# Norms of queries and keys in four 32-column matmuls, spread by way of DRAM; a new order of the layers' work; the means' scaling folded into the centring

## Chip, cores and metric

The kernel runs on all 8 cores of one Trainium2 chip. Each core computes one half of one batch element (640 of 1024 positions, with a halo that it recomputes), and nothing passes between cores. The metric is the device time of a run in microseconds (us), which is that of the slowest of the eight cores. The three runs shown of the kernel before took 927.53, 939.16 and 921.25 us, with a median of 927.53.

## What is computed

The reference adds to x two branches that both start from a layer norm of x: one plain causal attention with 16 heads of 8 channels, and a stack of six layers, each of them a local attention with 16 heads of 64 channels and a feed-forward part. What matters here, cut from it:

```
xn = layernorm(x)
x  = x + attn(xn) + layers(xn)
# one of the six layers:
q, k = l2norm(q) * qs, l2norm(k) * ksc          # norm over the 64 channels of a head
q, k = rotary(q) * scale, rotary(k) / scale
out  = softmax(mask(8 * q k^T)) v @ Wo           # windows of 32, each with the one before
x    = x + out
x    = x + (a * gelu(gate)) @ W2                 # a, gate = layernorm(shift(x)) @ W1 + b1
```

## The kernel before

The program is two stages, one after the other. Every engine has its own instruction stream, written by hand in the order in which the `for` loops of its block emit it, and waits on semaphores.

**The first attention** (`branch_a`) starts with the layer norm: VectorE (DVE) sums each token's 128 channels into `mean` (L317), scales the sums by 1/128 (L319), subtracts them (L321), squares (L323) and sums (L325); ScalarE (ACT) takes the inverse root; DVE scales; TensorE (PE) turns the tokens, and only then can the projections begin. Meanwhile GpSimd (POOL) clears buffers with memsets: `qs` (L290, 10240 bf16 columns), `ks` (L291, 16384 bf16 columns), then `vs` (L292, f32).

**The layers** (`branch_b`) run in slots. A slot `s` takes up one pair of heads of one chunk of 320 positions: 6 layers x 2 chunks x 8 pairs are 96 units, and in slot `s` unit `s` is projected (`project_qk`, `take_k`, `square_qk`, `take_q`), unit `s-1` normalised, unit `s-2` scored and put through the softmax, unit `s-3` turned and multiplied by its values, unit `s-4` projected out. Slots 3 to 7 of each eight also carry the feed-forward part of the chunk before (`mid_stream`, `mean` in slot 3, `centre`, `variance` in 4, `gain`, `pregate` in 5, `gates`, `upper`, `hidden` in 6, `down`, `next_stream` in 7). All engines pass the slots in the same order, so the time of the stage is 96 slots and a tail of 8.

The path of the norms of unit `u`, which the change touches:

- PE `sum_squares` (L1168): two matmuls of 320 columns against `headsum` put the sums of squares into bank `pk`, each head's sum repeated in 32 rows;
- ACT `logarithm` (L1037) and `invert` (L1043) make `rinvc` (128 x 320) from it, in the same slot;
- SyncE (SP) `spread` (L724): four transfers SBUF to SBUF lay `rinvc` out as `rinv` (128 x 2 x 320), at the end of the slot;
- DVE `normalise` (L881), in the next slot, multiplies the rotated q and k by it; PE `score` (L1177, L1184) uses them one slot later still.

SP also issues `swap` (L715, two transfers), which exchanges the channels of each rotary pair of raw q and k as soon as `take_q` has them; DVE's `rotate(u, 1)` (L872, out `swp`) waits for it as the last step of DVE's slot, and POOL's `add_rotated` (L815) adds the two halves. SP's queue is worked off strictly in order: a wait holds everything behind it. The other transfers there are the layouts of values (`lay_...`), and the loads of weights (`load_raw`, `load_out`, `load_ffn`).

Of the kernel before, what the change touches and what calls it, by code (L numbers as in the profile page):

```python
# [17 lines left out]
P = 128  # L18
# [15 lines left out]
NJ = 3  # L34
# [31 lines left out]
CONSTS = 2 * P + QB + 2 * KB  # L66
# [12 lines left out]
AHEAD = 12  # L79
TURNED = GROUP * W // P  # L80
# [65 lines left out]
def branch_a(nc, x, wA, cA, cA_misc, part_scr, m_scr, xnt, oa, load_next, turned_den, inv_den, den_scr):  # L146


    with ExitStack() as ctx:
# [164 lines left out]
        def _(dve):  # L314
# [8 lines left out]
            nc.vector.tensor_tensor(sq[:, :, :], xc[:, :, :], xc[:, :, :], ALU.mult).then_inc(ln, 1)  # L323
            dve.wait_ge(ln, 4)
# [69 lines left out]
        def _(act):  # L394
# [3 lines left out]
            act.wait_ge(ln, 5)  # L398
# [160 lines left out]
def branch_b(nc, first, w_qk, w_v, w_o, w_1, w_2, xnt, oa, turned_den, inv_den, den_scr, out):  # L559
# [10 lines left out]
    with ExitStack() as ctx:  # L570
# [7 lines left out]
        headsum = consts[:, 2 * P:2 * P + QB]  # L578
        cmask = consts[:, 2 * P + QB:CONSTS].rearrange("p (m n) -> p m n", m=2)
# [14 lines left out]
        lnss, rinvc, rinv = sb("lnss", [P, CH]), sb("rinvc", [P, 2, CH]), sb("rinv", [P, 2, 2, CH])  # L594
# [22 lines left out]
        summed, ln_done, rinvc_ready = sem("summed"), sem("ln_done"), sem("rinvc_ready")  # L617
# [74 lines left out]
        def _(sp):  # L692
# [75 lines left out]
            for s in range(NU):  # L768
                f, at = s // NP, s % NP
                for k in splits_of(s - 2, RING) if s > 1 else ():  # L770
                    load_raw(k)
                swap(s)
                if at in (2, 6):
                    lay_across(f, at // 4)
                if at in (1, 5):
                    lay_within(f, at // 4)
                l, at = s // (C * NP) + 1, s % (C * NP) - NP
                last_denominators(s)
                spread(s)
                if f % C and at in (0, 3):  # L780
                    lay_halo(f, at // 3)
# [7 lines left out]

            for c in range(C):  # L790
# [666 lines left out]
```

## Time and profile before

| | |
|---|---|
| time of the profiled execution | 927.03 us |
| span of its slowest core (core 5), first to last instruction | 925.5 us |
| spans of the other cores | 902.8 to 914.5 us |
| busy of core 5: PE, DVE, ACT, POOL | 769.3, 624.1, 585.2, 358.0 us |
| first matmul of the first attention | 29.7 us |
| first matmul of the layers | 256.3 us |
| mean granted TensorE clock | 0.943 |

Busy times are unions of an engine's instructions. Waiting, and the issuing of DMAs by SP, are not counted as busy. The page has no mean over slots; the views that follow were taken of the slowest core, except where another is named.

### The profile page before, as it was taken

Reading aid. Unit: us, or ns where it says so; the run is one execution under the profiler, and the core shown is the slowest. Engines: PE = TensorE matmul, PEld = TensorE weight load, DVE = VectorE, ACT = ScalarE, POOL = GpSimd, SP = SyncE. Lnnn points to the kernel's source line nnn. Section 1 sums busy time; section 2 is a strip of 40 time slices with the busy share of each in tenths; the row PEclk is TensorE's granted clock in tenths of the full one; section 3 lists DMA queues with packets and bytes.
Section 4 is the critical chain, followed back from the end, with each engine's and each line's share of the span. In section 5 each row is a group of like instructions: output and inputs, shape, how many; then the busy total and the mean of one; then the engine's idle time right before and its main releaser. Section 6 shows DMA issues by size and latency. Waiting matters only on the chain.

```text
span 925.5 us, 32130 instructions; the slowest of 8 cores (902.8 to 925.5 us)
## 1 busy us (share of the span) xinstructions
PE 769.3 (83%) x11036; PEld 460.9 (50%) x11036; DVE 624.1 (67%) x993; ACT 585.2 (63%) x1231; POOL 358.0 (39%) x328
## 2 busy tenths in 40 slices
PE   0526889897678989999999988989899989999984
PEld 0300223232245656666666656666566656666652
DVE  7547747671167767877777777777677767777752
ACT  0120456556667767777878677777877778777832
POOL 9200213122254545445443445425354344534320
PEclk9955799999979989999999999999999999999996
DMA  3054202020046564545654465545654365544410
GB/s 91 7 102 58 69 2 75 3 68 17 1 141 182 152 180 133 153 124 163 196 146 131 127 181 157 148 122 156 178 158 129 105 174 159 143 133 126 135 45 14
DMA packets 80277, 105.99 MB, mean 115 GB/s; under 512 B 14040, under 2 KB 55912, under 8 KB 79864
## 3 DMA queue, kind: packets, MB, share of 16 engines
q1 hardware_dynamic: 80120, 103.93, 40.8%
q8 instruction: 94, 1.54, 0.7%
q14 instruction: 63, 0.52, 0.2%
HBM read 24.32 MB, written 1.71 MB: 28 GB/s over the span
## 4 chain that ended last, share of the span: by engine, by line
PE 33%; SPq 13%; issue 8%; DVE 8%; DMA 6%; ACT 4%; POOL 1%; DVEq 0%; ACTq 0%; POOLq 0%
SPq L724 6%; PE pqk L1160 5%; DMA swp<-raw 5%; PE pqk L1168 4%; PE pout L1230 4%; PE py L1240 4%; PE pscore L1184 3%; PE pqk L1248 3%; SPq L715 2%; PE pturn L1200 2%; PE px L1263 1%; DVE rot L872 1%; DVE xa L935 1%; PE pturn L1263 1%; DMA rinv<-rinvc 1%
## 5 line engine op out<-in xcount | busy, mean ns | idle before, releaser
L819 POOL TENSOR_TENSOR prob<-prob,rec 128x320 f32<-128x320 f32 x96 | 92.1, 960 | 287.9 <-DVE rec L904 283.3
L815 POOL TENSOR_TENSOR rot<-rot,swp 128x640 f32<-128x640 f32 x96 | 154.2, 1607 | 51.2 <-DVE swp L872 51.2
L429 ACT ACTIVATE a_work<-a_pS 128x640 f32<-128x640 f32 x128 | 88.3, 704 | 105.9 <-PE a_pS L481 103.8
L872 DVE TENSOR_TENSOR rot<-raw,table 128x640 f32<-128x640 f32 x96 | 116.8, 1216 | 8.3 <-ACT raw L1032 7.9
L872 DVE TENSOR_TENSOR swp<-swp,table 128x640 f32<-128x640 f32 x96 | 82.5, 860 | 54.0 <-DMA swp<-raw 53.5
L1055 ACT ACTIVATE probt<-pturn 128x384 f32<-128x384 f32 x96 | 47.2, 492 | 96.6 <-PE pturn L1200 96.4
L376 DVE TENSOR_REDUCE a_halfmax<-a_pG 128x1 f32<-128x512 f32 x120 | 79.4, 687 | 40.0 <-PE a_pG L462 38.4
L310 POOL TENSOR_TENSOR a_diag<-a_work,a_misc 128x128 f32<-128x128 f32 x80 | 36.4, 455 | 174.0 <-ACT a_work L429 170.7
L881 DVE SCALAR_TENSOR_TENSOR qkn<-rinv,rot 128x640 f32<-128x640 f32 x96 | 78.6, 818 | 22.6 <-DMA rinv<-rinvc 15.9
L1230 PEld LDWEIGHTS pout<-probt,vals_past 64*64 64x64 f32 x1152 | 61.4, 135 | 59.2 <-issue 59.2
L1230 PE MATMUL pout<-probt,vals_past 64*64 64x32 f32 x1152 | 75.0, 223 | 15.2 <-ACT probt L1055 15.2
L1160 PE MATMUL pqk<-x_high,wqk_high 128*128 128x320 f32 x192 | 72.9, 380 | 15.2 <-DVE x_low L845 7.4
L1240 PE MATMUL py<-ot,wo 128*128 128x320 f32 x192 | 79.1, 494 | 1.6 <-ACT ot L1065 1.6
L1168 PE MATMUL pqk<-sq,consts 128*64 128x320 f32 x384 | 74.6, 467 | 2.1 <-ACT sq L1025 2.1
L1184 PE MATMUL pscore<-qkn 64*32 64x64 f32 x3840 | 74.7, 221 | 0.0
L1230 PE MATMUL pout<-probt,vals_own 64*64 64x32 f32 x1152 | 74.3, 221 | 0.0
L887 DVE TENSOR_REDUCE negm<-pscore 128x5 f32<-128x320 f32 x96 | 46.8, 488 | 35.3 <-PE pscore L1184 34.0
L1025 ACT ACTIVATE sq<-pqk 128x640 f32<-128x640 f32 x96 | 67.5, 703 | 1.1 <-PE pqk L1160 0.9
L1184 PEld LDWEIGHTS pscore<-qkn 64*32 64x32 f32 x3840 | 59.0, 108 | 14.6 <-issue 3.6
L1019 ACT ACTIVATE raw<-pqk,scales 128x320 f32<-128x320 f32 x96 | 50.6, 527 | 24.5 <-PE pqk L1160 24.0
L1230 PEld LDWEIGHTS pout<-probt,vals_own 64*64 64x64 f32 x1152 | 61.9, 137 | 0.0
L1160 PE MATMUL pqk<-x_high,wqk_low 128*128 128x320 f32 x192 | 60.3, 314 | 0.0
(164 smaller groups left out, 1808.7 us busy)
## 6 DMA issues: line engine op xcount, KB each, us to landing
swp<-raw SPq DMA_DIRECT2D x192, 160.0 KB, 2.3
rinv<-rinvc SPq DMA_DIRECT2D x384, 80.0 KB, 2.3
vals_past<-vals_own SPq DMA_DIRECT2D x24, 384.0 KB, 4.6
raw_w<-in_w_qk SPq DMA_DIRECT2D x24, 256.0 KB, 3.5
raw_w<-in_w_v SPq DMA_DIRECT2D x12, 256.0 KB, 3.5
wo<-in_w_oB SPq DMA_DIRECT2D x24, 128.0 KB, 2.5
vals_past<-vals_own SPq DMA_DIRECT2D x24, 128.0 KB, 2.4
w<-in_w SPq DMA_DIRECT2D x6, 384.0 KB, 3.4
```

The costliest lines, as they stand in the source:

```text
L376: ins = nc.vector.tensor_reduce(halfmax[0:rows, t, c:c + 1], gbank(n)[0:rows, :], axis=AX.X, op=ALU.max, negate=True)
L429: nc.scalar.activation(prob[:, n % NPROB, :].rearrange("p (c n) -> p c n", c=C), chunks((pS0, pS1)[n % 2]), ACT.Exp, scale=SCALE_A).then_i ...
L815: nc.gpsimd.tensor_tensor(rot[:, u % 2, :, :], rot[:, u % 2, :, :], swp[:, u % 2, :, :], ALU.add).then_inc(rotated, 1)
L819: nc.gpsimd.tensor_tensor(prob[:, u % 2, 0:NB, :], prob[:, u % 2, 0:NB, :], rec[:, u % 2, :].rearrange("p (b o) -> p b o", o=1).broadcast_ ...
L872: nc.vector.tensor_tensor(dst[:, u % 2, :, :], src[:, u % 2, :, :], table[:, which:4:2, cols], ALU.mult).then_inc(done, 1)
L881: nc.vector.scalar_tensor_tensor(qkn[:, q:k + 1:k - q, at:at + CH], rinv[:, u % 2, :, :], 1e12, rot[:, u % 2, :, :], ALU.min, ALU.mult).th ...
L1025: nc.scalar.activation(sq[:, :, :], pqk[:, :, 0:CH], ACT.Square).then_inc(squared, 1)
L1160: last = nc.tensor.matmul(dst[:, 0:CH], wqk[wn][:, u % NP, k * P:(k + 1) * P], xs[xn][:, f % 2, WIN:WIN + CH], start=(n == 0), stop=(n == ...
L1168: last = nc.tensor.matmul(pk[QB * k:QB * (k + 1), 0:CH], headsum, sq[:, k, :], start=True, stop=True, skip_group_check=True)
L1184: last = nc.tensor.matmul(pscore[at:at + SUB, b * KB:(b + 1) * KB], qkn[rows, q_slot(u), WIN + key:WIN + key + SUB], qkn[rows, k_slot(u), ...
L1230: last = nc.tensor.matmul((pout, odd)[par][DB * h:DB * (h + 1), t * QB + sub * SUB:t * QB + (sub + 1) * SUB], vals[sub][keys, t, head:head ...
L1240: nc.tensor.matmul(py[f % 2][:, 0:CH], wo[:, l % 2, p, :], ot[:, u % 2, :], start=(p == 0), stop=(p == NP - 1), skip_group_check=True).the ...
```

## The change

**First attention.** The instruction that scales the means is gone. One `scalar_tensor_tensor` computes `xc = mean * (-1/128) + xtok` from the unscaled sums. The memsets of `qs` and `ks` write the same bytes as f32 words, half as many elements.

**Norms.** `sum_squares` makes four matmuls, each with 32 stationary columns and 160 moving ones (one half chunk of q or k), into four bands of 32 rows of `pk`. `lnss`, `rinvc` and the ACT instructions on them are 160 wide. `save_norms` writes 8 rows of `rinvc` (one for each head and half) to a DRAM buffer `norm_scr`, and `spread` reads each of them back into 64 partitions, in two transfers.

**Order.** On SP, `spread(s-1)` moves to the start of slot `s`, ahead of `swap(s)`; `save_norms(s)` stands where the layouts are. On DVE, `denominators` comes before `normalise`, `next_stream` before `rotate(new, 0)`, `hidden` after `reciprocals`. On ACT, the load of the gelu table moves up within slot 5. On PE, `down` comes before `project_out`, `pregate(f, 0)` before `project_values`, `mean` after `values`.

```diff
+SUMS = P // 4
+PART = CH // 2
+TWO_ONES = float(np.array([0x3F803F80], np.uint32).view(np.float32)[0])
...
-            nc.gpsimd.memset(qs[:, :], 0.0).then_inc(zeroed, 1)
-            nc.gpsimd.memset(ks[:, :], 1.0).then_inc(zeroed, 1)
+            nc.gpsimd.memset(qs[:, :].bitcast(F32), 0.0).then_inc(zeroed, 1)
+            nc.gpsimd.memset(ks[:, :].bitcast(F32), TWO_ONES).then_inc(zeroed, 1)
...
-            nc.vector.tensor_scalar(mean[:, :], mean[:, :], 1.0 / D, None, ALU.mult).then_inc(ln, 1)
+            nc.vector.scalar_tensor_tensor(xc[:, :, :], bc(mean), -1.0 / D, xtok[:, :, :], ALU.mult, ALU.add).then_inc(ln, 1)
             dve.wait_ge(ln, 2)
-            nc.vector.tensor_tensor(xc[:, :, :], xtok[:, :, :], bc(mean), ALU.subtract).then_inc(ln, 1)
...
-        lnss, rinvc, rinv = sb("lnss", [P, CH]), sb("rinvc", [P, 2, CH]), sb("rinv", [P, 2, 2, CH])
+        lnss, rinvc, rinv = sb("lnss", [P, PART]), sb("rinvc", [P, 2, PART]), sb("rinv", [P, 2, 2, CH])
...
+            def save_norms(u):
+
+                sp.wait_ge(rinvc_ready, u + 1)
+                sp.dma_start(norm_scr[u % 2], rinvc[0:P:SUMS // 2, u % 2, :]).then_inc(norms_saved, 16)
+
             def spread(u):
 
-                sp.wait_ge(rinvc_ready, u + 1)
+                sp.wait_ge(norms_saved, 16 * (u + 1))
                 if u >= 2:
                     sp.wait_ge(qk_ready, u - 1)
-                for k in range(2):
-                    for a in range(2):
-                        sp.dma_start(rinv[a:P:2, u % 2, k, :], rinvc[HALF * k:HALF * (k + 1), u % 2, :]).then_inc(rinv_in[u % 2], 16)
+                for h in range(2):
+                    rows = norm_scr[u % 2].rearrange("(k h) n -> h k n", h=2)[h:h + 1]
+                    sp.dma_start(rinv[DB * h:DB * (h + 1), u % 2, :, :].rearrange("p k (c n) -> p (k c) n", n=PART),
+                                 rows.broadcast_to([DB, 4, PART])).then_inc(rinv_in[u % 2], 16)
...
             for s in range(NU):
                 f, at = s // NP, s % NP
                 for k in splits_of(s - 2, RING) if s > 1 else ():
                     load_raw(k)
+                if s:
+                    spread(s - 1)
                 swap(s)
+                if f % C and at in (0, 3):
+                    lay_halo(f, at // 3)
+                last_denominators(s)
                 if at in (2, 6):
                     lay_across(f, at // 4)
+                save_norms(s)
                 if at in (1, 5):
                     lay_within(f, at // 4)
-                last_denominators(s)
-                spread(s)
-                if f % C and at in (0, 3):
-                    lay_halo(f, at // 3)
...
+                if (f := at_ffn(s, 7)) is not None:
+                    next_stream(f)
                 if new is not None:
                     rotate(new, 0)
-                if (f := at_ffn(s, 7)) is not None:
-                    next_stream(f)
                 if (f := at_ffn(s, 7)) is not None and f + C < NF:
                     split_tokens(f + C)
+                if soft is not None:
+                    denominators(soft)
                 if older is not None:
                     normalise(older)
-                if soft is not None:
-                    denominators(soft)
...
                 for k in range(2):
-                    last = nc.tensor.matmul(pk[QB * k:QB * (k + 1), 0:CH], headsum, sq[:, k, :], start=True, stop=True,
-                                            skip_group_check=True)
+                    for half in range(2):
+                        at = SUMS * (2 * k + half)
+                        last = nc.tensor.matmul(pk[at:at + SUMS, 0:PART], headsum, sq[:, k, PART * half:PART * (half + 1)],
+                                                start=True, stop=True, skip_group_check=True)
...
+                if (f := at_ffn(s, 7)) is not None:
+                    down(f)
                 if leaving is not None:
                     project_out(leaving)
-                if (f := at_ffn(s, 7)) is not None:
-                    down(f)
```

SP's queue before, in two slots of the layers that follow each other (two transfers of `swap`, four of `spread` in each; `vals_past` are the layouts of values, `raw_w` a load of weights):

```order
L700 DMA raw_w<-in_w_qk 128x2x256 [waits w_split]
L715 DMA swp<-raw 64x640 [waits raw_ready,rotated]
L715 DMA swp<-raw 64x640
L759 DMA vals_past<-vals_own 96x2x512 [waits v_taken,valued]
L724 DMA rinv<-rinvc 64x320 [waits rinvc_ready,qk_ready]
L724 DMA rinv<-rinvc 64x320 x3
L715 DMA swp<-raw 64x640 [waits raw_ready,rotated]
L715 DMA swp<-raw 64x640
L765 DMA vals_past<-vals_own 32x2x512 [waits v_taken]
L766 DMA vals_past<-vals_own 32x512
L724 DMA rinv<-rinvc 64x320 [waits rinvc_ready,qk_ready]
L724 DMA rinv<-rinvc 64x320 x3
```

The same place of the changed kernel, whose line numbers are its own (`norm_scr` is the buffer in DRAM):

```order
L701 DMA raw_w<-in_w_qk 128x2x256 [waits w_split]
L730 DMA rinv<-norm_scr 64x4x160 [waits norms_saved,qk_ready]
L730 DMA rinv<-norm_scr 64x4x160
L716 DMA swp<-raw 64x640 [waits raw_ready,rotated]
L716 DMA swp<-raw 64x640
L721 DMA norm_scr<-rinvc 8x160 [waits rinvc_ready]
L766 DMA vals_past<-vals_own 96x2x512 [waits v_taken,valued]
L730 DMA rinv<-norm_scr 64x4x160 [waits norms_saved,qk_ready]
L730 DMA rinv<-norm_scr 64x4x160
L716 DMA swp<-raw 64x640 [waits raw_ready,rotated]
L716 DMA swp<-raw 64x640
L772 DMA vals_past<-vals_own 32x2x512 [waits v_taken]
```

The four transfers that ended a slot have become one small one there and two at the head of the next slot, where `swap` now queues behind a wait for `norms_saved`.

DVE in a slot 7 before (maximum, difference and rotation of q and k, then the new stream and its split, the normalising, the denominators):

```order
L887 TENSOR_REDUCE negm<-pscore 128x5
L894 TENSOR_TENSOR below<-pscore,negm 128x320
L872 TENSOR_TENSOR rot<-raw,table 128x640
L935 SCALAR_TENSOR_TENSOR xa<-px,par,xb 64x320 x2
L843 CAST x_high<-xa 128x352
L845 TENSOR_TENSOR x_low<-xa,x_high 128x352
L881 SCALAR_TENSOR_TENSOR qkn<-rinv,rot 128x2x320
L900 TENSOR_REDUCE den<-prob 128x5
L904 RECIPROCAL rec<-den 128x5
```

The same slot of the changed kernel:

```order
L897 TENSOR_REDUCE negm<-pscore 128x5
L904 TENSOR_TENSOR below<-pscore,negm 128x320
L945 SCALAR_TENSOR_TENSOR xa<-px,par,xb 64x320 x2
L882 TENSOR_TENSOR rot<-raw,table 128x640
L853 CAST x_high<-xa 128x352
L855 TENSOR_TENSOR x_low<-xa,x_high 128x352
L910 TENSOR_REDUCE den<-prob 128x5
L891 SCALAR_TENSOR_TENSOR qkn<-rinv,rot 128x2x320
L914 RECIPROCAL rec<-den 128x5
```

The new stream has moved ahead of the rotation, and the normalising, which waits for `rinv`, behind the denominators; the reciprocals stay last.

## Rows read from the trace of the kernel before

**Rows 1.** Spans of the cores: us from first to last instruction, mean granted clock.

```profile
core 5: 925.5 us, clock 0.943
...
core 7: 914.5 us, clock 0.941
```

**Rows 2.** Timeline of core 5's start: start us, us, engine, line, operation [idle before].

```profile
6.44 17.07 DVE L319 TENSOR_SCALAR a_mean<-a_mean 128x8 f32<-128x8 f32 x1
9.73 13.76 POOL L291 MEMSET a_kstack<- 128x16384 bf16 x1
23.42 3.54 POOL L292 MEMSET a_vs<- 128x4096 f32 x1
23.61 1.23 DVE L321 TENSOR_TENSOR a_xc<-a_xtok,a_mean 128x1024 f32<-128x1024 f32 x1
```

**Rows 3.** The same stretch of core 7.

```profile
7.96 1.22 DVE L317 TENSOR_REDUCE a_mean<-a_xtok 128x8 f32<-128x1024 f32 x1 [7.96 <-DMA a_xtok<-in_x]
...
9.92 1.22 DVE L321 TENSOR_TENSOR a_xc<-a_xtok,a_mean 128x1024 f32<-128x1024 f32 x1
```

**Rows 4.** Windows: the sixteen slots of one layer; length, then busy us of each engine.

```profile
472.70:477.93 5.23, 5.23 (x101) 3.47 (x100) 3.25 (x6) 4.00 (x9) 2.40 (x2) 1.00 0.61 172
...
509.18:517.09 7.91, 6.38 (x104) 4.49 (x103) 7.00 (x14) 4.14 (x11) 2.26 (x2) 1.00 0.34 94
...
sum 105.49, PE 97.47 PEld 66.42 DVE 79.22 ACT 80.11 POOL 48.06; mean PE 6.09 PEld 4.15 DVE 4.95 ACT 5.01 POOL 3.00
```

**Rows 5.** Waits, whole span: engine, line, what it waited for: us, times, longest.

```profile
DVE swp L872 <- DMA swp<-raw: 53.5, 37, 3.5
...
DVE qkn L881 <- DMA rinv<-rinvc: 15.9, 23, 2.2
```

**Rows 6.** Groups of PE's matmuls: count | busy us, mean ns of one | idle before.

```profile
L1168 PE MATMUL pqk<-sq,consts 128*64 128x320 f32 x384 | 74.6, 467 | 2.1 <-ACT sq L1025 2.1
...
L518 PE MATMUL a_pacc<-a_work,a_vs 128*32 128x320 f32 x256 | 23.0, 442 | 4.7 <-ACT a_work L429 4.7
...
L518 PE MATMUL a_pacc<-a_work,a_vs 128*32 128x192 f32 x32 | 2.1, 338 | 0.0
...
L518 PE MATMUL a_pacc<-a_work,a_vs 128*32 128x128 f32 x32 | 1.7, 285 | 0.0
```

**Rows 7.** Timeline of PE: one unit's sums, and eight matmuls of the first attention.

```profile
480.93 0.76 PE L1168 MATMUL pqk<-sq,consts 128*64 128x320 f32 x4
...
150.37 0.75 PE L518 MATMUL a_pacc<-a_work,a_vs 128*32 128x320 f32 x8
```

**Rows 8.** Groups of ACT: logarithm and exponential, 320 columns wide and 8.

```profile
L1043 ACT ACTIVATE rinvc<-lnss,epsc 128x320 f32<-128x320 f32 x96 | 52.8, 550 | 0.2
...
L1037 ACT ACTIVATE lnss<-pqk,epsc 128x320 f32<-128x320 f32 x96 | 50.7, 528 | 13.9 <-PE pqk L1168 13.7
...
L399 ACT ACTIVATE a_lnvar<-a_var,a_eps 128x8 f32<-128x8 f32 x1 | 0.3, 301 | 25.2 <-DVE a_var L325 25.2
```

**Rows 9.** Timelines of ACT, SP and DVE: one unit's norms on their way.

```profile
488.06 0.55 ACT L1043 ACTIVATE rinvc<-lnss,epsc 128x320 f32<-128x320 f32 x1
...
488.74 3.31 SPq L724 DMA_DIRECT2D rinv<-rinvc  x4
...
493.81 0.83 DVE L881 SCALAR_TENSOR_TENSOR qkn<-rinv,rot 128x640 f32<-128x640 f32 x1 [0.45 <-DMA rinv<-rinvc]
```

**Rows 10.** DMA issues: count, KB of one, median us from issue to landing.

```profile
rinv<-rinvc SPq DMA_DIRECT2D x384, 80.0 KB, 2.3
...
gate<-den_scr SPq DMA_DIRECT2D x4, 80.0 KB, 2.1
...
den_scr<-inv_den SPq DMA_DIRECT2D x4, 10.0 KB, 1.4
```

**Rows 11.** SP's issues of tile `rinv` and `gate`: ns min/median/max of one.

```profile
L724 SPq DMA_DIRECT2D rinv<-rinvc x384: 475/582/2067, 261.9 to 887.2; - x192
...
L742 SPq DMA_DIRECT2D gate<-den_scr x4: 418/420/1881, 285.0 to 287.8; - x4
```

More of the change, by code:

```diff
@@ L556, in _, with branch_b @@
             pe.wait_ge(normed, NG - 1)
-def branch_b(nc, first, w_qk, w_v, w_o, w_1, w_2, xnt, oa, turned_den, inv_den, den_scr, out):
+def branch_b(nc, first, w_qk, w_v, w_o, w_1, w_2, xnt, oa, turned_den, inv_den, den_scr, norm_scr, out):
     with ExitStack() as ctx:
@@ L788, in _ @@
                         load_ffn(l)
+            spread(NU - 1)
             for c in range(C):
@@ L945, in _ @@
                     nc.vector.reciprocal(inv_den[:, :], turned_den[:, :]).then_inc(recd, 1)
+                if (f := at_ffn(s, 3)) is not None:
+                    mid_stream(f)
+                if soft is not None:
+                    subtract(soft)
+                if (f := at_ffn(s, 7)) is not None:
+                    next_stream(f)
+                if new is not None:
+                    rotate(new, 0)
+                if (f := at_ffn(s, 7)) is not None and f + C < NF:
+                    split_tokens(f + C)
+                if soft is not None:
+                    denominators(soft)
                 if s == 6:
@@ L972, in _ @@
                     scale_by_deviation(f)
+                if (f := at_ffn(s, 6)) is not None:
+                    for j in range(NJ):
+                        hidden(f, j)
                 if s == NU + C:
@@ L1036, in logarithm @@
                 act.wait_ge(summed, u + 1)
[L1037 removed]
+                nc.scalar.activation(lnss[:, :], pk[:, 0:PART], ACT.Ln, scale=LN_SCALE, bias=epsc[:, 2:3]).then_inc(ln_done, 1)
             def invert(u):
@@ L1125, in _ @@
                     invert(new)
+                if at_ffn(s, 5) is not None:
+                    nc.scalar.preload_act_table_set(GELU_SET)
                 if fills > 0:
@@ L1135, in _ @@
                     take_values(n + 1, px)
-                if at_ffn(s, 5) is not None:
-                    nc.scalar.preload_act_table_set(GELU_SET)
         @block.tensor
@@ L1302, in _ @@
                     sum_squares(new)
+                if (f := at_ffn(s, 5)) is not None:
+                    pregate(f, 0)
+                if fills > 0:
+                    pe.wait_ge(squared, s + 1)
+                    pe.wait_ge(raw_ready, 2 * s + 2)
+                    project_values(n, pq)
+                if (f := at_ffn(s, 4)) is not None:
+                    variance(f)
+                if ending is not None and (at_ffn(s, 5) is not None or at_ffn(s, 6) is not None):
+                    pe.wait_ge(taken, ending + 1)
                 if NU <= s < NU + C:
@@ L1313, in _ @@
                     last.then_inc(fin, 1)
-                if fills > 0:
-                    pe.wait_ge(squared, s + 1)
-                    pe.wait_ge(raw_ready, 2 * s + 2)
-                    project_values(n, pq)
+                if ending is not None:
+                    values(ending)
+                if (f := at_ffn(s, 6)) is not None:
+                    for j in range(NJ):
+                        upper(f, j)
                 if (f := at_ffn(s, 3)) is not None:
                     mean(f)
-                if (f := at_ffn(s, 4)) is not None:
-                    variance(f)
-                if ending is not None:
-                    values(ending)
-                if ending is not None and (at_ffn(s, 5) is not None or at_ffn(s, 6) is not None):
-                    pe.wait_ge(taken, ending + 1)
-                if (f := at_ffn(s, 5)) is not None:
-                    pregate(f, 0)
+                if fills > 1:
+                    project_values(n + 1, px)
                 if (f := at_ffn(s, 5)) is not None:
@@ L1330, in _ @@
                         pregate(f, j)
-                if (f := at_ffn(s, 6)) is not None:
-                    for j in range(NJ):
-                        upper(f, j)
-                if fills > 1:
-                    project_values(n + 1, px)
 def build(nc, a, out):
```

41 lines of the change are left out of this document (14 added, 27 removed).

## The prediction

> **What bounds the kernel now.** I read four views, in this order. First the spans of the cores, because the time is that of the slowest. Core 5 takes 925.5 us, the next slowest, core 7, takes 914.5 us [rows 1]; around the span lie 927.03 - 925.5 = 1.5 us. The execution of 927.03 us is half a us from the median of 927.53, so a sum made against it can be set beside the median as it is.
>
> Second, the timelines of the start, for what sets core 5 apart. There the 128 x 8 scaling of the means (L319) lasts 17.07 us, from 6.44 to 23.51, which is when POOL's memset of `ks` is over (9.73 + 13.76 = 23.49), and the centring starts at 23.61 [rows 2]. On core 7 the centring starts at 9.92, right behind the memset before that one [rows 3], and the other six cores read as core 7 does. So the scaling cannot run beside these memsets. Seven cores slip in between the two, core 5 misses the gap and starts its first matmul 13.7 us later than they do. One core in eight that misses it is enough, since the time is that of the slowest.
>
> Third, the slots of the layers, as windows from one `project_qk` to the next. One layer's sixteen slots take 105.5 us, 6.59 each, and PE is busy for 97.5 of them [rows 4]. In a short slot (5.23 us) it is busy throughout; in others it idles, 1.5 us of 7.91 in a slot 7, where DVE is busy for 7.00 [rows 4]. So PE is what most slots wait for, and 8.0 us a layer belong to something else.
>
> Fourth, the waits, for that something. DVE waits 53.5 us for `swap`'s transfers and 15.9 for `rinv` [rows 5]. Both stand in SP's queue, where four issues of `spread` hold back the `swap` of the next slot.
>
> **The start of the first attention.** The scaling goes; one instruction reads both the means and the tokens from SBUF. The trace has no such instruction beside a memset, but its nearest row is the old centring, which also has two SBUF inputs: at 23.61 it ran 1.23 us within the memset of `vs` that began at 23.42, and on core 7 at 9.92, 1.22 us beside the memset of `ks` that begins at 9.73 [rows 2, 3]. So I take 1.23 us. The first matmul then comes 23.61 - 6.44 = 17.2 us earlier on core 5. On core 7 the sums end at 7.96 + 1.22 = 9.18, so it gains from 9.92 to about 9.3, 0.6 us. What sets the kernel's time is then the slowest core of a field without core 5's delay: 925.5 - 914.5 = 11.0, and 0.6 more, **11.6 us**. The upper bound is core 5's own 17.2; the lower is 0.6, if the run compared against had no such core. The narrower memsets end sooner and nothing waits for them.
>
> The Trainium skill (SBUF — State Buffer, section "Who interferes with whom") says that VectorE's `tensor_scalar` can enter a mode that takes the port pair it shares with GpSimd, and that an instruction with two SBUF inputs contends only with a GpSimd instruction that reads SBUF. The rows agree with both: 17.07 us beside memsets for the one, 1.23 for the other.
>
> **The sums of squares.** The two 64-column matmuls of a unit show as four records in 0.76 us [rows 7], since an f32 matmul passes twice; the group has 384 records for 96 units [rows 6]. The two run side by side, or it would take twice that. That four 32-column ones also do is seen in the first attention: eight records of 32 stationary columns and 320 moving ones in 0.75 us [rows 7]. One record lasts 442 ns at 320 columns, 338 at 192 and 285 at 128 [rows 6], so about 312 at 160. The union of 0.75 is one record and the 0.31 by which the second pass starts later, which halves with the columns: 0.31 + 0.15 = 0.46. PE saves **0.30 us** per unit. From below: 0.13, if only the record shrinks (442 - 312). From above: half of 0.76, 0.38.
>
> The logarithm takes 528 ns at 320 columns and 301 at 8 [rows 8], 0.73 ns a column, so 160 fewer save 0.12 us; the exponential (550 ns) I take alike. ACT saves 0.24 us per unit, and `rinvc` is ready 0.30 + 0.24 = 0.54 us sooner in its slot.
>
> **The norms by way of memory.** Now: `rinvc` is done at 488.06 + 0.55 = 488.61, the four issues take 3.31 us, DVE has its data at 493.81, 5.2 us later [rows 9]. Then: the write to memory, whose nearest row lands 1.4 us after its issue; the reading, whose nearest row is the broadcast from memory to `gate`, 2.1 us [rows 10], after a first issue of 0.42 to 0.58 [rows 11]. With 0.3 for the handovers that is 1.4 + 0.5 + 2.1 + 0.3 = 4.3 us. If the memory transfers take the 2.3 of a loaded queue [rows 10], and an issue 0.83 (3.31 / 4), it is 2.3 + 0.8 + 2.3 + 0.3 = 5.7. So the norms arrive between 0.9 us sooner and 0.5 later after `rinvc`, which is itself 0.54 sooner. I cost this at nothing: the 0.54 covers the 0.5. Without that cover, 0.5 us would show where DVE already waits, in the short slots, 4 of 16: 24 x 0.5 = 12 us.
>
> The Trainium skill (DMA: Bandwidth & Descriptors, section "Anatomy of one DMA — SWDGE (gpsimd) path") puts the fixed cost of a transfer at about 2.0 us, most of it the receipt from the target memory, heaviest for HBM. It speaks against a detour; here the write to DRAM landed in 1.4 us, faster than 2.3 for SBUF to SBUF. By the page's figure, an estimate, the norms would arrive in 4.9 us, still within the two ends above.
>
> SP issues two wide transfers and a small one in place of four: 3 x 0.58 against 4 x 0.58, so at least 0.6 us a slot are free, up to 1.6 where four took 3.31. But `swap` now queues behind the wait for the write: it can start about 1.4 + 0.2 + 2 x 0.58 = 2.8 us after `rinvc`, against 3.4 now (488.61 to the end of the issues at 492.05). With the loads of weights now ahead of `spread` in the loading slots, I set both at nothing too. If the relief tells, it is worth up to half of the 8.0 us a layer that PE idles, 6 x 4 = 24 us.
>
> **The new order.** On DVE the normalising gives way to one reduction, which helps late norms; the reciprocals, which POOL and then PE's `turn` wait for, keep their place. `next_stream` and `down` move up by one instruction each, `mean` and the gelu table move within slots in which PE idles. I cost these at nothing beside the terms above; the slots 7 are where something could come of it.
>
> **Sum.** 96 units x 0.30 = 28.8 us on PE. In the slots where PE idles it is not PE alone that must get shorter, but there ACT's 0.24 and SP's 0.6 come off as well. 927.0 - 11.6 - 28.8 = 886.6, **887 us**. Its own range is 927 - 17 - 36 = 874 to 927 - 6 - 19 = 902: PE's saving between two thirds (the slots in which it idles least) and 0.38, the start between half and all.
>
> **The rivals.**
> - *SP's relief tells as well.* For it: DVE's 53.5 us for `swap`. Against: the loads stand before `spread` now. 887 - 24 = 863 us.
> - *The layers gain next to nothing*, because PE's saving turns into waits: in `score` for late norms or in `swap`. For it: DVE already waits 69 us for these two. Against: the 0.54 us. Then 927 - 11.6 - 6 = about 909 us, which is the edge between faster and the same.
> - *Slower: the round trip decides.* `spread`'s wait for `norms_saved` holds `swap`, and with it DVE, POOL and the score of each unit. Price: the cover is 1.4 + 0.6 of relief + 0.54 = 2.5 us of landing, and each us beyond that lengthens all 96 slots by as much. At a landing of 2.9 us it has eaten the 40 us, at 3.2 the time is 927 - 40 + 63 = 950 us. Against: the row of 1.4.
> - *The four matmuls do not run side by side.* Eight passes of 0.15 and a tail of 0.16 are 1.4 us for 0.76, 96 x 0.6 = 58 us more: 973 us. Against: the eight records in 0.75.
>
> **How the numbers follow.** Forecast 0.60; SP's relief as well 0.15; layers gain nothing 0.17, a third of it below 909; slower by the round trip 0.05; by the matmuls 0.03. A measurement of this kernel tells about 2% from no change, 909 and 946 us. Faster: 0.60 + 0.15 + 0.06 = 0.81; same: 0.11; slower: 0.08. The range reaches from the first rival's 863 to the second's, 910.
>
> **What would show it.** `a_xc` starts at 6.4 to 9.3 on all cores, and their spans lie closer together: right for the start. A unit's sums show as eight records in about 0.46 us, and the sixteen slots of a layer take about 100.7 us. If `rinv` is what DVE waits for in many slots, or the wait for `norms_saved` in SP's queue ends `swap`'s idle time, the second or third rival is at work. What would make the prediction wrong is a kernel of before that in other runs has no core that misses the gap, or slots that stay at 6.6 us with a less busy PE.

## The result, and the profile after

The changed kernel is slower: 956.0 us median (953.91 to 965.01), 1.042 times the kernel before, with a 95% interval of 1.036 to 1.048. The four runs of the kernel before that were made beside it have a median of 924.39 us. Forecast were 887 us. In some executions the cores of one half of the chip show a lower granted clock and the time is some per cent longer; the ratios, here and below, leave these out, the medians in us do not. The profiled execution took 953.91 us. What follows are its slowest core, core 1, and of the spans the slowest and the shortest.

```profile
core 1: 952.4 us, clock 0.915
core 2: 934.8 us, clock 0.931
```

No single core stands apart now, as core 5 did in [rows 1]: all eight are slower than core 5 was, at a lower mean clock.

**The start** came as forecast. Timelines of DVE and POOL (columns as in [rows 2]):

```profile
9.42 1.23 DVE L322 SCALAR_TENSOR_TENSOR a_xc<-a_mean,a_xtok 128x1024 f32<-128x1024 f32 x1
...
5.46 6.93 POOL L294 MEMSET a_kstack<- 128x8192 f32 x1
```

The centring runs 1.23 us in the middle of a memset, where the scaling of [rows 2] took 17.07.

**The sums** too. One unit's on PE (timeline), and ACT's two instructions (groups, columns as in [rows 8]):

```profile
528.63 0.48 PE L1180 MATMUL pqk<-sq,consts 128*32 128x160 f32 x8
```

```profile
L1053 ACT ACTIVATE rinvc<-lnss,epsc 128x160 f32<-128x160 f32 x96 | 40.1, 417 | 0.2
L1047 ACT ACTIVATE lnss<-pqk,epsc 128x160 f32<-128x160 f32 x96 | 37.7, 393 | 2.9 <-PE pqk L1180 2.7
```

Eight records in 0.48 us for 0.76 [rows 7], and 0.27 us less on ACT: the four matmuls do run side by side.

**The norms** did not. This is one unit's way in the timelines of ACT, SP, DVE and PE, as [rows 9] show it before:

```profile
529.90 0.41 ACT L1053 ACTIVATE rinvc<-lnss,epsc 128x160 f32<-128x160 f32 x1
...
530.39 0.60 SPq L721 DMA_DIRECT2D norm_scr<-rinvc  x1
...
532.85 1.37 SPq L730 DMA_DIRECT2D rinv<-norm_scr  x2
...
538.49 0.82 DVE L891 SCALAR_TENSOR_TENSOR qkn<-rinv,rot 128x640 f32<-128x640 f32 x1 [1.85 <-DMA rinv<-norm_scr]
...
539.68 0.30 PE L1189 MATMUL pscore<-mask,identb 128*128 128x320 bf16 x1 [1.96 <-DVE qkn L891]
```

`rinvc` is done at 530.31, the write is issued at once, the reading 2.5 us after `rinvc`, and DVE starts at 538.49, 8.2 us after `rinvc`; it was 5.2. DVE had nothing to do for 1.85 us, and PE, one step on, for 1.96. TensorE's clock then fell. Windows of PE around this place (columns as in [rows 4], with PEclk, DMA share and GB/s at the end):

```profile
532.90:539.70 6.80, 4.25 (x101) 3.19 (x100) 4.14 (x7) 4.39 (x12) 4.45 (x4) 1.00 0.84 207
540.70:544.10 3.40, 3.40 (x15) 1.98 (x16) 3.35 (x6) 0.89 (x2) 2.35 (x2) 0.50 0.57 129
```

After 6.8 us in which PE was busy for 4.25, and 1 us more, it ran for 3.4 us at half its clock (1.2 of 2.4 GHz). So a late norm can be paid twice, as idle time and as a stretch at half the clock behind it.

Over the whole span, the waits (columns as in [rows 5]) and the DMA issues (as in [rows 10]):

```profile
SPq L725 <- DMA norm_scr<-rinvc: 103.8, 83, 4.6
...
DVE qkn L891 <- DMA rinv<-norm_scr: 84.5, 64, 3.4
...
PE pscore L1189 <- DVE qkn L891: 62.5, 52, 5.3
...
DVE swp L882 <- DMA swp<-raw: 10.4, 16, 2.0
```

```profile
swp<-raw SPq DMA_DIRECT2D x192, 160.0 KB, 3.2
rinv<-norm_scr SPq DMA_DIRECT2D x192, 160.0 KB, 3.8
...
gate<-den_scr SPq DMA_DIRECT2D x4, 80.0 KB, 2.7
```

DVE waits 84.5 us for `rinv`, 15.9 before, and 10.4 for `swp`, 53.5 before [rows 5]: the wait has moved from one tile to the other and grown. The reading lands 3.8 us after its issue, not 2.1 to 2.3.

### The profile page after: what moved, and what is told of

The parts are those of the page before. It is cut to its first block, busy times and chain, and to the rows that moved or that the text cites. A ratio compares the mean times of both kernels' runs of the same rounds, so it can differ in the third digit from the quotient of the medians.

```text
span 952.4 us, 32896 instructions; the slowest of 8 cores (934.8 to 952.4 us)
## 1 busy us (share of the span) xinstructions
PE 767.1 (81%) x11420; PEld 471.7 (50%) x11420; DVE 594.1 (62%) x992; ACT 558.9 (59%) x1231; POOL 350.8 (37%) x328
## 4 chain that ended last, share of the span: by engine, by line
PE 29%; DMA 21%; SPq 7%; issue 7%; ACT 5%; DVE 5%; DVEq 0%; ACTq 0%; POOL 0%; POOLq 0%
DMA rinv<-norm_scr 15%; DMA norm_scr<-rinvc 7%; PE py L1252 5%; PE pscore L1196 4%; PE pqk L1170 3%; SPq L730 3%; DVE qkn L891 3%; PE pout L1242 3%; PE pqk L1260 2%; PE pturn L1212 2%; PE pqk L1180 2%; PE px L1275 2%; PE pscore L1189 1%; PE pturn L1275 1%; ACT rinvc L1053 1%
## 5 line engine op out<-in xcount | busy, mean ns | idle before, releaser
L829 POOL TENSOR_TENSOR prob<-prob,rec 128x320 f32<-128x320 f32 x96 | 95.6, 996 | 349.8 <-DVE rec L914 349.8
L891 DVE SCALAR_TENSOR_TENSOR qkn<-rinv,rot 128x640 f32<-128x640 f32 x96 | 79.0, 823 | 84.8 <-DMA rinv<-norm_scr 84.5
L882 DVE TENSOR_TENSOR rot<-raw,table 128x640 f32<-128x640 f32 x96 | 97.4, 1015 | 7.2 <-ACT raw L1042 6.7
L882 DVE TENSOR_TENSOR swp<-swp,table 128x640 f32<-128x640 f32 x96 | 92.0, 958 | 10.8 <-DMA swp<-raw 10.4
L1252 PE MATMUL py<-ot,wo 128*128 128x320 f32 x192 | 85.3, 529 | 1.6 <-ACT ot L1075 1.6
L1189 PE MATMUL pscore<-mask,identb 128*128 128x320 bf16 x96 | 30.2, 315 | 64.2 <-DVE qkn L891 62.5
L1196 PE MATMUL pscore<-qkn 64*32 64x64 f32 x3840 | 80.3, 231 | 0.0
L1196 PEld LDWEIGHTS pscore<-qkn 64*32 64x32 f32 x3840 | 63.7, 115 | 16.2 <-issue 11.8
L910 DVE TENSOR_REDUCE den<-prob 128x5 f32<-128x320 f32 x96 | 46.5, 484 | 39.5 <-ACT prob L1059 39.4
```

The costliest lines, as they stand in the source:

```text
L829: nc.gpsimd.tensor_tensor(prob[:, u % 2, 0:NB, :], prob[:, u % 2, 0:NB, :], rec[:, u % 2, :].rearrange("p (b o) -> p b o", o=1).broadcast_ ...
L882: nc.vector.tensor_tensor(dst[:, u % 2, :, :], src[:, u % 2, :, :], table[:, which:4:2, cols], ALU.mult).then_inc(done, 1)
L891: nc.vector.scalar_tensor_tensor(qkn[:, q:k + 1:k - q, at:at + CH], rinv[:, u % 2, :, :], 1e12, rot[:, u % 2, :, :], ALU.min, ALU.mult).th ...
L1196: last = nc.tensor.matmul(pscore[at:at + SUB, b * KB:(b + 1) * KB], qkn[rows, q_slot(u), WIN + key:WIN + key + SUB], qkn[rows, k_slot(u), ...
L1252: nc.tensor.matmul(py[f % 2][:, 0:CH], wo[:, l % 2, p, :], ot[:, u % 2, :], start=(p == 0), stop=(p == NP - 1), skip_group_check=True).the ...
```

## The experiments

The theory (A): the way by memory makes the norms late, and late norms hold `normalise` and `score`. Within it, either the many small pieces of the reading are to blame (A1) or the trip through DRAM (A2), and of that trip the write or the reading. The rival (D): the new order of DVE, PE and ACT costs the time. Kernels are compared by their ratio to the kernel before, as run beside them on the same chip; 0.01 is about 9 us.

All runs in one table first. Three of them leave work out, and serve to measure alone: `half_sums` and `half_pieces` compute half of the norms, `read_only` writes those of two units only. The parts are means over units 1 to 95 of the slowest core (of core 0 for `norms_back`; in `two_queues` of SP's two transfers), from the traces: end of `rinvc` to `spread`'s first issue; first issue to end of the last; from there to the landing.

| kernel | to first issue | issues | landing | sum, us | ratio to before (95%) |
|---|---|---|---|---|---|
| `two_queues` | 0.26 | 1.32 | 2.08 | 3.66 | 1.149 (1.143 to 1.155) |
| before | 0.57 | 2.77 | 1.82 | 5.16 | 1 |
| `norms_back` | 0.51 | 2.69 | 1.98 | 5.19 | 0.994 (0.989 to 0.998) |
| `start` | 0.59 | 2.80 | 1.86 | 5.25 | 0.989 (0.982 to 0.995) |
| `half_sums` | 0.63 | 2.84 | 1.94 | 5.41 | 0.985 (0.977 to 0.994) |
| `half_pieces` | 0.70 | 2.99 | 1.90 | 5.59 | 0.989 (0.980 to 0.997) |
| `read_only` | 0.66 | 1.47 | 3.56 | 5.69 | 0.980 (0.975 to 0.986) |
| `quick` | 2.48 | 1.19 | 3.25 | 6.92 | 1.031 (1.025 to 1.036) |
| `one_run` | 2.43 | 1.20 | 3.45 | 7.08 | 1.008 (1.004 to 1.012) |
| `write_wait` | 2.98 | 2.66 | 1.81 | 7.45 | 1.047 (1.037 to 1.056) |
| `start_norms` | 2.52 | 1.38 | 3.70 | 7.60 | 1.042 (1.033 to 1.051) |
| changed | 2.75 | 1.39 | 3.63 | 7.77 | 1.042 (1.036 to 1.048) |
| `swap_first` | 5.61 | 1.41 | 3.12 | 10.14 | 1.205 (1.198 to 1.213) |
| `one_issue` | 5.55 | 0.57 | 8.97 | 15.09 | 1.443 (1.434 to 1.453) |

Where SP issues all of these transfers, the time does not follow the sum up to 5.7 us; from 7.1 us on it is longer than before, and the longer the later the norms, as far as the intervals tell. `two_queues` and `quick`, in which ACT issues some, do not fit: more than the norms' arrival decides there.

### Norms' path put back: `norms_back`

`sum_squares`, `logarithm`, `invert`, `spread` and SP's loop as before; start and order as changed.

```diff
-            def save_norms(u):
+            def spread(u):
 
                 sp.wait_ge(rinvc_ready, u + 1)
-                sp.dma_start(norm_scr[u % 2], rinvc[0:P:SUMS // 2, u % 2, :]).then_inc(norms_saved, 16)
...
-                sp.wait_ge(norms_saved, 16 * (u + 1))
...
+                for k in range(2):
+                    for a in range(2):
+                        sp.dma_start(rinv[a:P:2, u % 2, k, :], rinvc[HALF * k:HALF * (k + 1), u % 2, :]).then_inc(rinv_in[u % 2], 16)
```

> The changed kernel with the norms' path of before put back (two matmuls of 320 columns, four transfers SBUF to SBUF at the end of the slot); the new start and the new order of DVE, PE and ACT stay. Theory A (the way by memory makes the norms late: 7.8 us from rinvc to landing in the changed kernel against 5.2 before, and DVE's normalising and PE's score wait for it): the wait of DVE for rinv falls from 84 us back to about 16, and the time to about 915 us (927 less the start's 11.6). Theory D (the new order of DVE, PE and ACT is what costs): it stays above 940 us, and DVE's wait for rinv stays small while another one is long.

Measured: 921.6 us, ratio 0.994 (0.989 to 0.998). DVE's wait for `rinv` falls from 84.5 to 2.0 us (core 0). The norms' path carries the whole loss.

### Only the start: `start`

> The kernel before with the new start alone (means scaled within the centring, memsets as f32 words). As forecast: the centring starts at 6.4 to 9.5 us on all cores, and the time falls by 11.6 us, to about 915 us; at least 0.6 us, if the runs that it is compared with have no core that is late at the start; at most 17.

Measured: 916.2 us, ratio 0.989, about 10 us of the 11.6 forecast (4 to 16 by the interval). This is the start of the changed kernel by itself, and faster than both kernels. Against `norms_back` the two intervals overlap: with the old norms the new order gives nothing that shows.

### The old order with the new norms: `start_norms`

> The changed kernel with the old order of DVE, PE and ACT: only the start and the norms' path (four matmuls, DRAM, SP's order) are new. Theory A (the norms' path makes it slower): within 1% of the changed kernel's 956 us. Theory D (the new order of the engines makes it slower): about 887 us, what start and matmuls were forecast to give, and at most 925.

Measured: 963.2 us, ratio 1.042, that of the changed kernel. D falls: the order of DVE, PE and ACT neither costs nor helps, within the 1% of the intervals.

### The worth of PE's saving: `half_sums`

```diff
-                    last = nc.tensor.matmul(pk[QB * k:QB * (k + 1), 0:CH], headsum, sq[:, k, :], start=True, stop=True,
+                    last = nc.tensor.matmul(pk[QB * k:QB * (k + 1), 0:PART], headsum, sq[:, k, 0:PART], start=True, stop=True,
```

> The kernel before with the new start, and with sums, logarithm and exponential over only the first 160 of 320 columns (the other half of rinvc is a constant, so half of the norms are left out). PE passes two matmuls of 160 columns, as long as the four of the change (two records for each pair); the norms' four transfers SBUF to SBUF stay. Measures the term of PE's and ACT's saving by itself. If it is worth what was forecast (0.30 us x 96): 916 less 29, about 887 us, at least 897. If PE's saving turns into waits for other engines: 910 us or more.

Measured: 909.8 us, ratio 0.985 against 0.989 of `start`: about 3 us, less than the intervals are wide, and 8 in `read_only`, which saves the same on PE and ACT and has SP's relief too. In the profiled executions the stretch from the first `project_qk` to the last is 611 us (median of the cores) against 621.5; but in `half_pieces` below, with the same saving on PE and ACT, it is 621.5 as well. So between nothing and 10 us came, and not 29 by any of these. One layer in windows (columns as in [rows 4]), first of `start` (slots 3, 6, 9, 14 and the sum of sixteen), then of `half_sums` (slots 6, 9, 14 and the sum):

```profile
470.25:479.73 9.48, 7.57 (x105) 5.05 (x102) 7.61 (x13) 5.05 (x12) 3.94 (x3) 0.82 0.44 128
...
492.48:499.55 7.07, 6.37 (x104) 4.33 (x103) 3.82 (x7) 6.53 (x14) 1.91 (x2) 1.00 0.48 137
...
513.42:518.64 5.22, 5.22 (x100) 3.47 (x99) 3.41 (x6) 3.98 (x9) 2.51 (x2) 1.00 0.51 131
...
545.31:552.69 7.38, 6.37 (x105) 4.33 (x103) 4.12 (x8) 7.32 (x15) 3.49 (x3) 1.00 0.74 218
...
sum 107.64, PE 98.77 PEld 67.58 DVE 80.23 ACT 79.73 POOL 48.02; mean PE 6.17 PEld 4.22 DVE 5.01 ACT 4.98 POOL 3.00
```

```profile
487.99:495.23 7.24, 6.12 (x105) 4.35 (x103) 3.71 (x7) 6.53 (x14) 2.51 (x2) 1.00 0.50 142
...
508.73:513.68 4.95, 4.95 (x101) 3.46 (x99) 3.18 (x5) 3.48 (x8) 2.68 (x2) 1.00 0.42 97
...
541.38:549.23 7.85, 6.09 (x104) 4.32 (x103) 3.42 (x7) 7.47 (x14) 3.49 (x3) 1.00 0.77 216
...
sum 105.76, PE 93.04 PEld 64.87 DVE 80.97 ACT 75.88 POOL 49.49; mean PE 5.82 PEld 4.05 DVE 5.06 ACT 4.74 POOL 3.09
```

In slot 9 PE is busy throughout, and 0.27 us of PE's time is 0.27 us of the slot. In slots 6 and 14, where ACT is busy for 6.5 and 7.4 us, PE loses the same 0.25 to 0.28 and the slot gets no shorter. Over the layer PE's busy time falls by 5.7 us and the slots by 1.9. Slot 3 of this layer of `start` ran at a mean clock of 0.82 and took 9.48 us, so even 1.9 flatters. It is one layer of one execution of each.

### Small pieces without DRAM: `half_pieces`

```diff
-                        sp.dma_start(rinv[a:P:2, u % 2, k, :], rinvc[HALF * k:HALF * (k + 1), u % 2, :]).then_inc(rinv_in[u % 2], 16)
+                        sp.dma_start(rinv[a:P:2, u % 2, k, :].rearrange("p (c n) -> p c n", n=PART),
+                                     rinvc[HALF * k:HALF * (k + 1), u % 2, 0:PART].rearrange("p (o n) -> p o n", o=1).broadcast_to([HALF, 2, PART])).then_inc(rinv_in[u % 2], 16)
```

> As half_sums, but spread writes the 160 computed columns twice, so its four transfers move 512 pieces of 640 bytes (as in the changed kernel) and not 256 of 1280, SBUF to SBUF, with no write to DRAM. Theory A1 (the number of small pieces is what lands late): landing after the last issue rises from 1.8 us towards 3 and the time lies 15 us or more above half_sums. Theory A2 (the trip through DRAM): landing and time stay within 1% of half_sums.

Measured: 916.3 us, ratio 0.989 against 0.985 of `half_sums`, landing 1.90 against 1.94. Between SBUF and SBUF twice the pieces of half the size land no later, and the times differ by less than the intervals: A1 falls for them.

### One run of 2560 bytes for four of 640: `one_run`

```diff
-                sp.dma_start(norm_scr[u % 2], rinvc[0:P:SUMS // 2, u % 2, :]).then_inc(norms_saved, 16)
+                sp.dma_start(norm_scr[u % 2].rearrange("h k n -> k h n"), rinvc[0:P:SUMS // 2, u % 2, :]).then_inc(norms_saved, 16)
...
-                                 rows.broadcast_to([DB, 4, PART])).then_inc(rinv_in[u % 2], 16)
+                                 norm_scr[u % 2, h:h + 1].rearrange("a k n -> a (k n)").broadcast_to([DB, 2 * CH])).then_inc(rinv_in[u % 2], 16)
```

> The changed kernel, with the buffer in DRAM laid out so that each of spread's two transfers reads 64 times one run of 2560 bytes, in place of 256 runs of 640; the write keeps its 8 rows. Theory A1 (the many small descriptors of the reading make it land late): issue to landing of rinv falls from 3.8 us to about 2.7, what the broadcast from den_scr to gate takes in the same kernel, and the time from 956 to 920 to 935 us. Theory A2 (the round trip of a transfer to and from DRAM, not its number of descriptors): landing stays at 3.5 or more and the time above 945 us.

Measured: 935.5 us, ratio 1.008. The time falls as A1 says, the landing does not: 3.6 us from issue for 3.8, as A2 says.

```profile
rinv<-norm_scr SPq DMA_DIRECT2D x192, 160.0 KB, 3.6
```

The table shows where it comes from: each of the three parts is shorter by 0.2 to 0.3 us, the write and the issues too (the write lands 1.93 us after its issue on average, 2.28 in the changed kernel). Neither theory had that. By the ratios 0.7 us less are worth 31 us here; how fewer pieces of the reading make the write quicker is not shown.

### The write alone, and the reading alone: `write_wait`, `read_only`

`write_wait` keeps the four transfers SBUF to SBUF, and puts ahead of them a write that nobody reads:

```diff
+            def save_norms(u):
+
+                sp.wait_ge(rinvc_ready, u + 1)
+                sp.dma_start(norm_scr[u % 2], rinvc[0:P:SUMS // 2, u % 2, 0:PART]).then_inc(norms_saved, 16)
...
-                sp.wait_ge(rinvc_ready, u + 1)
+                sp.wait_ge(norms_saved, 16 * (u + 1))
```

> The kernel before with the new start, the four transfers SBUF to SBUF kept, but in the changed kernel's order of SP: eight rows of rinvc are written to DRAM (160 columns each, which nothing reads), and spread waits at the head of the next slot for that write. PE's sums stay at 320 columns. It adds the write half of the detour alone. Theory A (late norms cost the time): rinvc to landing rises from 5.2 to about 7 us; between the changed kernel and one_run 0.7 us of this latency were worth 20 us, so 916 + 50, about 965 us. If the write is hidden and only the reading is dear: at most 930 us.

`read_only` is the changed kernel without the write, but for the first two units:

```diff
-                sp.wait_ge(norms_saved, 16 * (u + 1))
+                sp.wait_ge(rinvc_ready, u + 1)
+                if u < 2:
+                    sp.wait_ge(norms_saved, 16 * (u + 1))
...
-                save_norms(s)
+                if s < 2:
+                    save_norms(s)
```

> The changed kernel without the write to DRAM, except for the first two units: spread reads those norms again and again, at the same place in SP's order, and waits for rinvc alone (so all later units take the norms of the first two, and are wrong). It keeps the reading half of the detour with its 512 pieces of 640 bytes. If the write and the wait for it are what makes the norms late: rinvc to landing falls from 7.8 to about 5.4 us (0.4 + 1.4 + 3.6), and the time to 910 to 920 us, near half_sums. If the reading is as dear as the write: 930 us or more.

Measured: 968.8 us, ratio 1.047, for the write alone; 905.2 us, ratio 0.980, for the reading alone. Waits of the first, then of the second:

```profile
DVE qkn L890 <- DMA rinv<-rinvc: 117.8, 71, 3.6
...
PE pscore L1186 <- DVE qkn L890: 54.6, 36, 3.4
...
DVE swp L881 <- DMA swp<-raw: 16.4, 16, 2.0
```

```profile
DVE qkn L894 <- DMA rinv<-norm_scr: 29.1, 20, 3.0
PE pscore L1192 <- DVE qkn L894: 26.2, 19, 4.2
```

The reading takes 3.8 us here as well, and costs nothing that shows: its two issues are 1.3 us shorter than four, and from `rinvc` to the landing the whole takes 5.69 us for 5.41 in `half_sums`. SP's new order is in `read_only` as well, so it is not the loss by itself. The write, and the wait for it, cost all. (In `write_wait` four issues at the head of the slot stand before `swap`, which is issued 2.56 us after its data and not 1.13 as in `start`. But DVE waits 16.4 us for `swp`, less than the 53.5 of [rows 5], so that is hardly its loss.)

From `rinvc` to `spread`'s first issue it takes 2.75 us in the changed kernel, and 0.66 in `read_only`. Of the 2.75 us, 2.28 are the write from its issue to its landing (1.77 at the least, by the updates of `norms_saved` in the trace); waits in SP's queue and handovers are the other 0.5.

From `read_only` to the changed kernel that is 2.1 us of lateness and 0.0615 x 924 = 57 us, 27 for each us; from `start` to `write_wait` 2.2 us and 53, 24 for each; from `read_only` to `one_run` 1.4 us and 26, 18 for each. The later part is dearer: 45 for each us from `one_run` to the changed kernel, and 64 from there to `swap_first`.

The clock over the same 560 us of the layers, of `start`, `read_only` and the changed kernel (windows):

```profile
300.00:860.00 560.00, 515.89 (x8611) 349.31 (x8613) 418.97 (x710) 425.63 (x957) 258.62 (x202) 0.99 0.54 150
```

```profile
300.00:860.00 560.00, 508.07 (x9070) 356.75 (x9059) 407.99 (x724) 407.47 (x971) 261.16 (x203) 0.97 0.54 152
```

```profile
300.00:860.00 560.00, 485.01 (x8444) 337.79 (x8445) 381.92 (x671) 380.74 (x905) 249.12 (x190) 0.95 0.53 142
```

With two levels of clock, 0.99, 0.97 and 0.95 mean about 11, 34 and 56 us of 560 at the lower one. From `read_only` to the changed kernel that is 22 us more, and work at half the clock loses half of its time: by this estimate at most some 11 of the 57 us are the clock's, and the rest is waiting.

### SP's order: `swap_first`

```diff
+                swap(s)
                 if s:
                     spread(s - 1)
-                swap(s)
```

> The changed kernel with swap ahead of spread in SP's queue. The third rival as it stands in the prediction has two parts: late norms, and swap held behind the wait for norms_saved. In the changed kernel swap is issued 0.97 us after its data are ready on average (1.09 before), so holding it should cost nothing: with late norms alone at work the time stays at 956 or rises, since spread now waits for swap's two issues. If the held swap was part of the loss: 945 us or less.

Measured: 1112 us, ratio 1.205. Direction as expected, size not: a held `swap` is not the loss, and the norms now wait for q of the next unit, and arrive 10.1 us after `rinvc`.

```profile
DVE qkn L891 <- DMA rinv<-norm_scr: 192.1, 66, 4.7
```

### Tries at a faster kernel: `one_issue`, `quick`, `two_queues`

`one_issue` reads both heads in one transfer, whose source has the dimensions [2 heads, 64 times the same, 640 columns]:

```diff
+                both = bass.AP(rows.tensor, rows.offset, [[step, 2], [0, DB], [one, n]])
+                sp.dma_start(rinv[:, u % 2, :, :], both).then_inc(rinv_in[u % 2], 16)
```

> one_run with its two reading transfers in one (128 runs of 2560 bytes): SP issues one instruction of 0.6 us and not two. Theory A: the norms land 0.5 us sooner (6.5 us after rinvc), which at 29 us for each us of latency is worth 15 us: about 920 us. Rival: the landing grows by what the issue saves, and the time stays at 935.

Measured: 1334 us, ratio 1.443. The same 128 pieces now land 9 us after the issue. The DMA view of two units, GB/s in 40 slices of 0.4 us:

```profile
GB/s 51 31 15 20 0 26 198 256 358 90 236 209 108 45 51 51 51 51 51 38 27 50 26 51 51 51 41 27 0 0 41 0 0 13 32 333 58 147 307 51
```

Once `swap`'s burst of 200 to 360 GB/s is through, the transfer trickles at 51. A packet of 2560 bytes took 103 ns in this stretch, so 51 GB/s is two at a time. The Trainium skill (DMA: Bandwidth & Descriptors, section "Why a DMA increments its semaphore by 16 and not by 1") says that a transfer runs on the largest number of DMA engines, up to 16, that divides the slowest dimension of both sides. Here that is 2, and the 51 GB/s agree.

`quick` is `one_run` with the write issued by ACT and the loads of weights behind `swap`; `two_queues` is `start` with two of the four transfers of `spread` issued by ACT. What ACT issues in `quick`:

```diff
+                act.wait_ge(rinvc_ready, u + 1)
+                nc.scalar.dma_start(norm_scr[u % 2].rearrange("h k n -> k h n"), rinvc[0:P:SUMS // 2, u % 2, :]).then_inc(norms_saved[u % 2], 16)
```

> one_run with the write issued by ACT right behind the exponential (SP's queue no longer stands between rinvc and the write) and the loads of weights behind swap and not ahead of spread. One_run's first issue of spread comes 2.4 us after rinvc on average and 1.9 at the least; this should come close to the least, so 0.5 us sooner, which at 16 to 23 us for each us of latency (one_run against half_sums, write_wait against start) gives 8 to 12 us: about 925 us. If ACT's time for issuing is on the path: 935 or more.

> The kernel before with the new start, and with two of the four transfers SBUF to SBUF of spread issued by ACT behind the exponential, two by SP as before. If the 2.8 us for which SP issues the four hold up the norms and the next swap (DVE waits 58 us for swap in the run with the new start): 1.2 us sooner each, and the time falls below 905 us. If ACT's 1.2 us of issuing are on the path instead: 916 us or more.

Measured: 953.2 us, ratio 1.031 (1.025 to 1.036), and 1061.7 us, ratio 1.149 (1.143 to 1.155). In `quick` the first issue still comes 2.48 us after `rinvc`, for 2.43. DVE's wait for `rinv` falls to 44.2 us, from 64.1 in `one_run`, and the time rises all the same. In `two_queues` the norms land 3.7 us after `rinvc`, the earliest of all, DVE waits 1.1 us for them and 14.2 for `swp` (15.0 and 58.0 in `start`), and yet only two kernels are slower. ACT takes up the values behind its issues; its groups for that, of `quick`, then of `two_queues`:

```profile
L1083 ACT ACTIVATE vals_own<-pqk 128x512 f32<-128x512 f32 (+1 forms) x60 | 35.7, 595 | 41.1 <-PE pout L1238 29.4 <-PE pqk L1256 7.8 <-ACT rinvc L1047 3.7
```

```profile
L1080 ACT ACTIVATE vals_own<-pqk 128x512 f32<-128x512 f32 (+1 forms) x60 | 35.7, 595 | 111.6 <-issue 65.8 <-PE px L1251 20.0 <-DMA vals_past<-vals_own 10.8
```

In `start` and `one_run` ACT idles for about 1 us in all ahead of this instruction, here for 41.1 and 111.6. In the second row "issue", 65.8 us, is time in which ACT waited for nothing that the profile shows, and what stands there in its stream are its own two issues, 0.57 us each (median). Both times are those of the expectations' second case, ACT's issuing on the path, and the rows fit it. How the whole loss comes of it is not shown, and stays open; in `quick` the loads of weights have moved too.

`start` remains the fastest kernel that leaves no work out, if only by a ratio whose interval overlaps that of `norms_back`.

## Why the prediction was wrong

**The start: right.** Core 5's delay is gone for the reason given, and the start alone is worth about 10 us of 11.6, within a wide interval.

**The sums: right in duration, wrong in worth.** In the unit shown PE saves 0.28 us, for 0.30. The step that failed is "96 units x 0.30 = 28.8 us", with the sentence that in slots where PE idles ACT's 0.24 and SP's 0.6 come off as well. `half_sums` took both PE's and ACT's time away, with the norms' transfers untouched, and gained 3 us by the ratios and 10 in the profiles; `read_only`, with SP's time as well, gained 8 and 11, and `half_pieces` nothing. The lower end of its own range, two thirds, was too high as well: a third came at the most. The layer shown suggests why: there the saving counts only in the slots where PE is busy from end to end. For a kernel without the detour the second rival's 909 us was the better estimate.

**The norms by way of memory: the step that decided.** "I cost this at nothing" failed. Forecast were 4.3 to 5.7 us from `rinvc` to the data; it is 7.8 on average, and the least parts over all units add up to 1.97 + 1.27 + 2.70 = 5.9. The prediction let a shorter reading pay for the write. For the reading it put down one issue and a landing taken from transfers that stand alone (2.1) or run SBUF to SBUF (2.3), 2.6 to 3.1 us together; the two issues and the landing take 5.0, no less than the 4.6 of the four transfers before. This is the larger error. So the write came on top: sized at 1.4 to 2.3 with 0.3 for handovers, it takes 2.75 with its waits. `read_only` shows that the reading by itself costs no more than the old transfers; `write_wait` shows that the write by itself costs the whole.

The Trainium skill (DMA: Bandwidth & Descriptors, section "Anatomy of one DMA — SWDGE (gpsimd) path") puts the fixed cost of a transfer, there one that GpSimd issues, at about 2.0 us, of which the prediction says that it "speaks against a detour". This trace agrees, with 1.77 us at the least and 2.28 on average for the write that SP issues; the row of 1.4 us that was held against it is of a write in another place. The 4.9 us worked out with the page's figure fell short all the same, since the reading was sized as above.

The price was at hand: "without that cover, 0.5 us would show" at 24 us for each us, from 4 short slots of 16. `write_wait`, `read_only` and `one_run` gave 18 to 27. Put with the measured 2.1 us of lateness against `read_only`, it gives 50 us. That this is near the measured 57 is in part luck, as the price is no constant.

**The third rival happened, by half of its mechanism.** The wait for `norms_saved` decides, and the time it named, 950, is close. But `swap` is not held by it: it is issued 0.97 us after its data (mean over the units), 1.09 before, and DVE's wait for `swp` fell to 10 us. What is held is the norm itself. Its cover of 2.5 us of landing was too large, as the write lands after 2.28 on average and the loss is there; its price of 96 us for each us was two to four times too high, against 18 to 45. That the two errors come out near the measured time is luck.

**The order: right.** `start_norms` has the ratio of the changed kernel, so the order is worth nothing beyond the intervals.

**The sum, with what was measured**, in us by the ratios: the start -10, sums and reading together -8 (`read_only`, -18 with the start), the write and the wait for it +57. That is +39 of 924, the 1.042 of the result. The sum closes because its last term is the difference of the two kernels; the independent measure of that term is `write_wait` against `start`, 53.

## What to carry to other kernels

A value that is needed one slot later has a budget: count from the instruction that makes it to the one that waits, on the mean unit of the loaded program, and put every transfer, wait and issue of a detour into it, with what else its queue issues between. Microseconds taken from an engine counted, in the layer shown, only in the slots in which it is busy from end to end; look at the slots one by one before multiplying by their number. In a chain of two dependent transfers the first completion has to be paid before the second can start: here 2.28 us for 5 KB.

## What was not expected of the hardware

- A transfer whose source begins with a dimension of 2 ran at 51 GB/s and landed after 9 us; the same bytes in two transfers whose sources begin with 64 landed after 3.5.
- After a stretch of 6.8 us with PE busy for 4.25, TensorE ran at half its clock for 3.4 us; of 560 us of the layers about 56 were at that level, for 11 in `start` with the old path.
- With two DMAs a unit issued by ACT, ACT idled for 65.8 us ahead of one of its instructions while it waited for nothing that the profile shows, and the kernel was 16% slower than `start`.
- A write of 5 KB to DRAM landed after 1.77 us at the least and 2.28 on average, where a write of 10 KB in another place had 1.4 [rows 10].
